# Copies of an input into token order: shared by two engines, then by three

## The chip, the cores and the metric

One core of one Trainium2 chip. The metric is device time in microseconds, the median of several runs. Times inside the kernel come from one profiled execution, counted from the start of its span. TensorE is PE in the profile, VectorE is DVE, ScalarE is ACT, GpSimd is POOL, and SyncE is SP.

## The reference

The input x has 8 images of 64 channels and 16 x 16 pixels, in float32. The kernel computes one block of a network:

```python
x = x + conv_ref(ln_c(x), ...)          # layer norm over channels, QKV, 5x5 depthwise and grouped
                                        # 1x1 convolution, ReLU linear attention, projection, batch norm
t = to_tokens(x)
t = t + ffn_ref(ln_t(t), ...)           # layer norm over channels, top 2 of 8 experts, GELU
x = from_tokens(t, x)
```

Only the start matters here: the layer norm's statistics over the 64 channels of each pixel, and the 192 rows of QKV that are made from the same pixels.

## The kernel before

**Layout.** Two images share the 128 partitions (64 channels each), so x arrives as X with 128 partitions and 1024 columns, four pairs of images by 256 pixels. SyncE brings it in two transfers of 512 columns each (lines 288 and 289, semaphores `x_in[0]` and `x_in[1]`), the first two of its queue. Everything that follows wants the pixels in another order, called token order: within each 512 columns, the pixels whose number leaves the same remainder by 4 stand together, as four quarters of 128 columns. `in_token_order(k, part)` gives target XP and source X of such a copy for half k: the target is contiguous, the source takes every sixteenth column of 32, four times over for each quarter. `pixel(j, rows)` (line 238) is the j-th group of 128 columns of XP, so groups 0 to 3 are the first half and 4 to 7 the second.

**The copies.** For each half, VectorE copies three quarters (`order_tokens`, line 582, instruction at line 584) and adds to `xp_v`; ScalarE copies the fourth (lines 404 and 406) and adds to `xp_s`. VectorE does the first half, then splits the depthwise weights into two parts (lines 595 and 596), then does the second half. On ScalarE the selection matrix SEL is rounded behind both copies (line 408). GpSimd at that time has done its memsets (lines 336 to 353), waits for the constants (line 356), sets a column of ones (line 357), and from line 360 waits for all four copies of RS before it makes the first two bands (line 363).

**What reads them.** TensorE's program is one list. It runs eight warm-up products on a tile of zeros (line 919; each is two passes in the profile, at line 911), then `turn_tokens(0)`, one more warm-up product, `turn_tokens(1)`, the centring of the QKV weights, four products of RS (selection matrix by depthwise weights), and the QKV products. `turn_tokens(k)` waits for VectorE's copy of half k, transposes its four groups (line 927), and waits for ScalarE's piece ahead of the fourth alone:

```python
pe.wait_ge(xp_v, k + 1)
for j in range(4 * k, 4 * k + 4):
    if j % 4 == 3:
        pe.wait_ge(xp_s, k + 1)
```

**What follows.** VectorE takes the statistics from the transposed tokens (line 590, sixteen instructions, four behind each two transposes) and works out the variance (lines 602 to 606, `var_ready`). ScalarE's queue holds, in this order, the copy of the centred weights (421), two copies of RS (418), the square root (426), the other two copies of RS, and its half of the scaling of QKV (413). VectorE makes the reciprocal deviation R1 with a Newton step (lines 610 to 615) and scales the other half of QKV (623). Then come transposes into QP (646 to 649), and TensorE's long run of convolution products as banded matrices (`band`), which ScalarE, VectorE and GpSimd fill. The tail of the kernel, attention and experts, isn't touched.

Of the kernel before, what the change touches and what calls it, by code (L numbers as in the profile page):

```python
# [22 lines left out]
ACT = mybir.ActivationFunctionType  # L23
# [46 lines left out]
def build(nc, x, w_qkv, w_dw, w_pw, w_proj, vectors, wg, w1, b1, w2, b2, consts, select, out):  # L70
    ctx = ExitStack()
    with ctx:  # L72
# [3 lines left out]
        def sem(name):  # L76
            return ctx.enter_context(nc.semaphore(name))
# [116 lines left out]
        x_in, dw_in = [sem("x_in_0"), sem("x_in_1")], sem("dw_in")  # L194
# [7 lines left out]
        rs_ready, rs_copied = sem("rs_ready"), sem("rs_copied")  # L202
        tokens_up, stats_done = sem("tokens_up"), sem("stats_done")
        wqc_ready, wqc_copied = sem("wqc_ready"), sem("wqc_copied")
        xp_v, xp_s = sem("xp_v"), sem("xp_s")
        var_ready, dev1_ready, r1_ready = sem("var_ready"), sem("dev1_ready"), sem("r1_ready")
        qkv_ready, scaled_v, scaled_s = sem("qkv_ready"), sem("scaled_v"), sem("scaled_s")
        qp_first, qp_ready = sem("qp_first"), sem("qp_ready")
# [20 lines left out]
        out_ready, stored, added = sem("out_ready"), sem("stored"), sem("added")  # L229
        v_chain = sem("v_chain")  # L230

        def in_token_order(k, part):

            pixels = slice(0, 3) if part == 0 else slice(3, 4)
            return (XP[:, 512 * k:512 * k + 512].rearrange("p (r q t) -> p r q t", q=4, r=4)[:, pixels],
                    X[:, 512 * k:512 * k + 512].rearrange("p (t q r) -> p r q t", q=4, r=4)[:, pixels])

        def pixel(j, rows):

            return XP[rows, 128 * j:128 * j + 128]  # L240
# [35 lines left out]
        def band_factors(g):  # L276

            return (band[:, g].rearrange("p d (x o) -> p (d x) o", o=I),
                    RS[:, g].rearrange("p d x -> p (d x)").unsqueeze(2).broadcast_to([128, DY * W, I]),
                    PW[:, g, :].unsqueeze(1).broadcast_to([128, DY * W, I]))  # L280
# [53 lines left out]
        @block.gpsimd  # L334
        def _(pool):
            pool.memset(WARM[:, :], 0.0).then_inc(warm_set, 1)
            pool.memset(IDT[:, :], 1.0).then_inc(ones_made, 1)
            pool.wait_ge(ones_made, 1)
            pool.affine_select(out=IDT[:, :], in_=IDT[:, :], pattern=[[1, 128]], compare_op=ALU.is_equal, fill=0.0,
                               base=0, channel_multiplier=-1).then_inc(ident_made, 1)  # L340
            pool.memset(CEN[:, :], 0.0).then_inc(ones_made, 1)
            pool.wait_ge(ones_made, 2)
            for h in range(2):
                same = slice(C * h, C * h + C)
                pool.memset(CEN[same, same], -1.0 / C).then_inc(ones_made, 1)
            pool.wait_ge(ones_made, 4)
            pool.affine_select(out=CEN[:, :], in_=CEN[:, :], pattern=[[1, 128]], compare_op=ALU.not_equal,
                               fill=1.0 - 1.0 / C, base=0, channel_multiplier=-1).then_inc(centre_made, 1)
            pool.memset(EPS1[:, :], LN_C_EPS).then_inc(pads_set, 1)
            pool.memset(HALF[:, :], -0.5).then_inc(pads_set, 1)  # L350
            pool.memset(EULER[:, :], float(np.e)).then_inc(pads_set, 1)
            pool.memset(SQ2[:, :, :, C:C + 1], LN_T_EPS).then_inc(pads_set, 1)
            pool.memset(KV[:, :, :, :], 0.0).then_inc(pads_set, 1)
            pool.wait_ge(pads_set, 5)

            pool.wait_ge(cst_in, 16)
            pool.tensor_copy(VM[:, :, :, :, :, HH].rearrange("p s h r b -> p (s h r) b"),
                             PAR.unsqueeze(1).broadcast_to([128, 8 * PAIRS, 2])).then_inc(ones_set, 1)

            pool.wait_ge(rs_copied, 4)  # L360
            pool.wait_ge(pw_in, 16)
            for g in range(ON_POOL):
                pool.tensor_tensor(*band_factors(g), ALU.mult).then_inc(band_p, 1)

            pool.wait_ge(vec_in, 16)
            pool.tensor_scalar(INV[:, 0, :], VEC[:, 3 * C:4 * C], BN_EPS, None, ALU.add).then_inc(bn_guarded, 1)
            pool.wait_ge(bn_guarded, 1)
            pool.tensor_tensor(INV[:, 1, 0:C // 2], INV[:, 0, 0:C // 2], HALF[:, 0:C // 2], ALU.pow).then_inc(inv_ready, 1)

            pool.tensor_tensor(INV[:, 1, C // 2:C], INV[:, 0, C // 2:C], HALF[:, C // 2:C], ALU.pow).then_inc(inv_ready, 1)  # L370


            def deviation(s):

                pool.wait_ge(v2_ready, s + 1)
                pool.tensor_tensor(SM[:, s, 1, :], SM[:, s, 0, :], HALF[:, 0:TILES], ALU.pow).then_inc(r2_ready, 1)  # L376

            def exponential(part):
                tiles = SOFTMAX_PARTS[part]
                pool.wait_ge(gap_ready, part + 1)  # L380
                pool.tensor_tensor(GAP[:, 1, tiles], EULER[:, tiles], GAP[:, 0, tiles], ALU.pow).then_inc(exp_ready, 1)  # L381

            deviation(0)
            deviation(1)
            deviation(2)
            exponential(0)
            deviation(3)
            exponential(1)

            s = PAIRS - 1  # L390
            pool.wait_ge(tokens_read, PAIRS)
            for e in range(E - 1):
                pool.wait_ge(y_read, E * s + e + 1)
                if e >= 1:
                    pool.wait_ge(added, e)
                pool.tensor_tensor(outs[:, s, :], outs[:, s, :], WY[:, e % 2, :], ALU.add).then_inc(added, 1)  # L396

        @block.scalar
        def _(act):
            act.dma_start(WDF[:, :], w_dw).then_inc(dw_in, 16)  # L400
            act.dma_start(SELF[:, :], select).then_inc(sel_in, 16)
            act.preload_act_table(ACT.Sqrt)
            act.wait_ge(x_in[0], 16)
            act.activation(*in_token_order(0, 1), ACT.Copy).then_inc(xp_s, 1)
            act.wait_ge(x_in[1], 16)
            act.activation(*in_token_order(1, 1), ACT.Copy).then_inc(xp_s, 1)
            act.wait_ge(sel_in, 16)
            act.activation(SEL[:, :], SELF[:, :], ACT.Copy).then_inc(sel_high, 1)

# [159 lines left out]
        def _(dve):  # L569
# [11 lines left out]

            def order_tokens(k):
                dve.wait_ge(x_in[k], 16)
                dve.tensor_copy(*in_token_order(k, 0)).then_inc(xp_v, 1)

            def statistics(k):
                for jp in (2 * k, 2 * k + 1):
                    dve.wait_ge(tokens_up, jp + 1)
                    for n in range(4):
                        i = dve.bn_stats(STATS[:, 4 * jp + n, :], PS[:, STATS_BANKS[jp], C * n:C * n + C])  # L590
                i.then_inc(stats_done, 1)

            order_tokens(0)
            dve.wait_ge(dw_in, 16)
            link(dve.tensor_copy(WD[:, :], WDF[:, :]))
            dve.tensor_tensor(WD[LOW:LOW + DX * I, :], WDF[LOW:LOW + DX * I, :], WD[LOW:LOW + DX * I, :].bitcast(F32),
                              ALU.subtract).then_inc(wd_split, 1)
            order_tokens(1)
            statistics(0)
            statistics(1)  # L600
# [308 lines left out]
        def _(pe):  # L909
# [11 lines left out]
            def turn_tokens(k):  # L921

                pe.wait_ge(xp_v, k + 1)
                for j in range(4 * k, 4 * k + 4):
                    if j % 4 == 3:
                        pe.wait_ge(xp_s, k + 1)
                    i = pe.transpose(PS[:, STATS_BANKS[j // 2], 128 * (j % 2):128 * (j % 2) + 128],  # L927
                                     pixel(j, slice(0, 128)), IDT[:, :])
                    if j % 2 == 1:
                        i.then_inc(tokens_up, 1)  # L930
# [22 lines left out]

            pe.wait_ge(ident_made, 1)
            turn_tokens(0)
            warm_up(1)
            turn_tokens(1)
            centre_weights()
            rs(0)
# [22 lines left out]
            for h in range(8):  # L982
                if h >= 4:
                    pe.wait_ge(conv_moved, h - 3)
                for q in (2, 1, 0) if h == 7 else (0, 1, 2):
# [11 lines left out]
                    for dy in (PAD, 0, 1, 3, 4):  # L997

                        first, last = max(0, PAD - dy), min(H, H + PAD - dy)
# [232 lines left out]
```

## Time and profile before

| what | value |
|---|---|
| median of 3 runs | 127.3 us (127.17 to 127.38) |
| the profiled execution | 127.27 us |
| its span, first to last instruction | 125.6 us |
| TensorE matmul busy | 120.7 us, 96% |
| TensorE weight load busy | 98.1 us, 78% |
| VectorE busy | 85.9 us, 68% |
| ScalarE busy | 84.6 us, 67% |
| GpSimd busy | 28.7 us, 23% |

A share of busy time is a mean over stages that are bound by different things. The stage that the diff touches lies between 3.8 and about 7 us. An instruction's length in the profile includes its start and end on the engine, so that instructions of one engine overlap a little: two that begin 0.21 us apart may each be 0.42 us long. Matmul ends are modelled, their begins are recorded.

### The profile page before, as it was taken

The numbers are of one execution on the slowest core, as the hardware profiler recorded it, in microseconds if no ns is written. First come the engines' busy times: TensorE is split into PE (matmuls) and PEld (weight loads), VectorE is DVE, ScalarE is ACT, GpSimd is POOL, SyncE is SP. The second block draws the span as 40 slices with busy tenths as digits, with TensorE's granted clock in tenths as the row PEclk, the third lists the DMA queues.
The fourth block names the chain that finished last, engine by engine and source line by source line (L and its number), as shares of the span: only waits on it lengthen the run. The fifth ranks groups of instructions, "written<-read, shape, count | busy, mean of one in ns | idle before, by whom it ended". The sixth has DMA issues, their size and how long they took to land.

```text
span 125.6 us, 2675 instructions
## 1 busy us (share of the span) xinstructions
PE 120.7 (96%) x916; PEld 98.1 (78%) x916; DVE 85.9 (68%) x273; ACT 84.6 (67%) x199; POOL 28.7 (23%) x35
## 2 busy tenths in 40 slices
PE   6999999999999999999999999999999999999990
PEld 6998899999999889897786786665866668666650
DVE  0789999999987887997985049991809155081552
ACT  4369999999973948159795597393782928739100
POOL 7007999600000000303280004000000000000681
PEclk9999999999999999999999999999999999999999
DMA  3789300000000000000000027039375100841001
GB/s 94 223 180 240 111 3 0 3 5 0 0 0 0 5 0 0 0 5 0 0 0 3 10 104 224 7 87 215 87 205 134 42 0 5 227 115 42 0 0 42
DMA packets 5078, 7.59 MB, mean 60 GB/s; under 512 B 1442, under 2 KB 3530, under 8 KB 5066
## 3 DMA queue, kind: packets, MB, share of 16 engines
q1 hardware_dynamic: 4832, 7.28, 22.0%
q10 hardware_dynamic: 234, 0.15, 0.4%
q8 instruction: 7, 0.11, 0.4%
q14 instruction: 5, 0.04, 0.1%
HBM read 6.84 MB, written 0.59 MB: 59 GB/s over the span
## 4 chain that ended last, share of the span: by engine, by line
PE 89%; DVE 3%; ACT 2%; issue 1%; POOL 1%; POOLq 1%; DVEq 0%
PE PS L911 57%; PE PS L1123 21%; PE PS L1015 3%; DVE MS L623 2%; PE PS L1021 2%; PE PS L927 1%; PE PS L1052 1%; POOL XP L396 1%; PE PS L1038 1%; PE PS L1079 1%; PE PS L975 1%; ACT RS L418 1%; PE PS L1082 1%; POOLq L72 1%; ACT MS L518 1%
## 5 line engine op out<-in xcount | busy, mean ns | idle before, releaser
L518 ACT ACTIVATE MS<-PS,B 128x512 f32<-128x512 f32 x48 | 28.9, 679 | 7.0 <-PE PS L911 7.0
L826 DVE SCALAR_TENSOR_TENSOR WY<-PS,B,BAND 128x256 f32<-128x256 f32 x32 | 14.4, 480 | 21.1 <-PE PS L1123 17.7
L911 PE MATMUL PS<-QP,BAND 128*128 128x120 f32 (+2 forms) x240 | 27.0, 275 | 0.2 <-DVE QP L646 0.2
L911 PEld LDWEIGHTS PS<-QP,BAND 128*128 128x128 f32 x240 | 26.9, 192 | 0.4 <-issue 0.4
L911 PE MATMUL PS<-XS,W1H 128*128 128x512 f32 x64 | 26.5, 414 | 0.0
L911 PE MATMUL PS<-XS,W1L 128*128 128x512 f32 x64 | 25.3, 396 | 0.0
L1123 PE MATMUL PS<-MS,W 128*64 128x256 f32 x192 | 22.3, 383 | 0.0
L1123 PEld LDWEIGHTS PS<-MS,W 128*64 128x64 f32 x192 | 13.2, 137 | 8.5 <-ACT MS L518 1.5
L436 ACT ACTIVATE BAND<-RS,PW 128x80 f32<-128x80 f32 x64 | 17.2, 429 | 0.0
L911 PEld LDWEIGHTS PS<-XS,W1H 128*128 128x128 f32 x64 | 12.0, 188 | 4.8 <-issue 0.9
L396 POOL TENSOR_TENSOR XP<-XP,WY 128x256 f32<-128x256 f32 x7 | 5.1, 727 | 41.1 <-DVE WY L826 40.2
L911 PEld LDWEIGHTS PS<-XS,W1L 128*128 128x128 f32 x64 | 12.1, 189 | 1.8
L376 POOL TENSOR_TENSOR SM<-SM,HALF 128x4 f32<-128x4 f32 x4 | 4.0, 1007 | 33.6 <-DVE SM L743 33.6
L832 DVE TENSOR_TENSOR XP<-XP,WY 128x256 f32<-128x256 f32 x25 | 10.5, 420 | 0.6 <-POOL XP L396 0.2
L579 DVE TENSOR_TENSOR BAND<-RS,PW 128x640 f32<-128x640 f32 x14 | 10.8, 807 | 0.0
L518 ACT ACTIVATE BAND<-PS,B 128x512 f32<-128x512 f32 x16 | 9.8, 698 | 0.0
L509 ACT ACTIVATE WT<-PS 16x256 f32<-16x256 f32 x4 | 1.5, 374 | 11.0 <-PE PS L1082 11.0
L1123 PE MATMUL PS<-BAND,W 128*64 128x256 f32 x64 | 7.6, 379 | 0.0
L1123 PEld LDWEIGHTS PS<-BAND,W 128*64 128x64 f32 x64 | 4.6, 137 | 2.3
L381 POOL TENSOR_TENSOR GAP<-EULER,GAP 128x8 f32<-128x8 f32 x2 | 3.3, 1636 | 12.0 <-DVE GAP L779 12.0
L649 DVE STREAM_TRANSPOSE QP<-MS 128x384 f32<-128x384 f32 x7 | 6.0, 858 | 0.0
L492 ACT ACTIVATE BAND<-PS 128x512 f32<-128x512 f32 x4 | 2.4, 597 | 4.9 <-PE PS L1038 4.9
(120 smaller groups left out, 168.6 us busy)
## 6 DMA issues: line engine op xcount, KB each, us to landing
BAND<-spread_dram SPq DMA_DIRECT2D x14, 256.0 KB, 4.6
W<-in_w_dram SPq DMA_DIRECT2D x3, 512.0 KB, 6.1
X<-in_x_dram SPq DMA_DIRECT2D x2, 256.0 KB, 3.2
BAND<-spread_dram SPq DMA_DIRECT2D x4, 128.0 KB, 2.9
out_dram<-XP SPq DMA_DIRECT2D x4, 128.0 KB, 1.7
VEC<-in_vectors_dram SPq DMA_DIRECT2D x1, 132.0 KB, 3.0
SELF<-in_select_dram ACTq DMA_DIRECT2D x1, 100.8 KB
WQ<-in_w_qkv_dram SPq DMA_DIRECT2D x2, 48.0 KB, 3.4
```

Of the source, the lines that this page charges most:

```text
L376: pool.tensor_tensor(SM[:, s, 1, :], SM[:, s, 0, :], HALF[:, 0:TILES], ALU.pow).then_inc(r2_ready, 1)
L381: pool.tensor_tensor(GAP[:, 1, tiles], EULER[:, tiles], GAP[:, 0, tiles], ALU.pow).then_inc(exp_ready, 1)
L396: pool.tensor_tensor(outs[:, s, :], outs[:, s, :], WY[:, e % 2, :], ALU.add).then_inc(added, 1)
L436: i = act.activation(band[:, g].rearrange("p d (x o) -> p o (d x)", o=I)[:, o], RS[:, g].rearrange("p d x -> p (d x)"), ACT.Copy, scale=PW ...
L518: act.activation(hidden(n), PS[:, h_bank(n), :], ACT.Gelu, bias=B1[:, k:k + 1]).then_inc(gelu_done, 1)
L579: dve.tensor_tensor(*band_factors(g), ALU.mult).then_inc(band_v, 1)
L649: dve.transpose(qp[:, 3 * h:3 * h + 3], head(h)).then_inc(qp_ready, 1)
L826: dve.scalar_tensor_tensor(out=WY[:, e % 2, :], in0=PS[:, bank, at:end], scalar=B2[:, e:e + 1], in1=WB[:, s % 2, e, :], op0=ALU.add, op1=A ...
L832: i = dve.tensor_tensor(outs[:, s, :], outs[:, s, :], WY[:, e % 2, :], ALU.add)
L911: return pe.matmul(PS[0:parts, bank, cols[0]:cols[1]], lhsT, rhs, start=start, stop=stop)
L1015: i = pe.matmul(PS[rows, CHAIN_BANK[s], 0:2 * KW], KR[:, s, r, rows], VM[:, s, half, r].rearrange("p b v -> p (b v)"), start=r == 0, stop= ...
L1123: i = pe.matmul(PS[C * b:C * b + C, bank, at:end], W2[:, KC * e + k, :], hidden(KC * (E * s + e) + k)[:, N * b:N * b + N], start=k == 0, s ...
```

## The change

A half is now copied in three pieces, by all three engines. In the first half VectorE takes quarters 0 and 1, GpSimd quarter 2 and ScalarE quarter 3. In the second half VectorE takes quarter 0, GpSimd quarter 1 and ScalarE quarters 2 and 3. GpSimd's copies stand behind its memsets and ahead of its wait for the constants. TensorE waits for GpSimd's piece ahead of the third transpose of the first half and the second of the second half, and for ScalarE's ahead of the fourth and the third.

```diff
-        xp_v, xp_s = sem("xp_v"), sem("xp_s")
+        xp_v, xp_s, xp_p = sem("xp_v"), sem("xp_s"), sem("xp_p")
...
-        def in_token_order(k, part):
-
-            pixels = slice(0, 3) if part == 0 else slice(3, 4)
+        def in_token_order(k, first, last):
+
+            pixels = slice(first, last)
...
             pool.wait_ge(pads_set, 5)
 
+            for k in range(2):
+                pool.wait_ge(x_in[k], 16)
+                pool.tensor_copy(*in_token_order(k, 2 - k, 3 - k)).then_inc(xp_p, 1)
+
             pool.wait_ge(cst_in, 16)
...
-            act.activation(*in_token_order(0, 1), ACT.Copy).then_inc(xp_s, 1)
+            act.activation(*in_token_order(0, 3, 4), ACT.Copy).then_inc(xp_s, 1)
             act.wait_ge(x_in[1], 16)
-            act.activation(*in_token_order(1, 1), ACT.Copy).then_inc(xp_s, 1)
+            act.activation(*in_token_order(1, 2, 4), ACT.Copy).then_inc(xp_s, 1)
...
-                dve.tensor_copy(*in_token_order(k, 0)).then_inc(xp_v, 1)
+                dve.tensor_copy(*in_token_order(k, 0, 2 - k)).then_inc(xp_v, 1)
...
-                    if j % 4 == 3:
+                    if j % 4 == 2 - k:
+                        pe.wait_ge(xp_p, k + 1)
+                    if j % 4 == 3 - k:
                         pe.wait_ge(xp_s, k + 1)
```

## Rows read from the trace of the kernel before

**Rows 1.** The page: busy time by engine, and the granted clock in 40 slices.
```profile
PE 120.7 (96%) x916; PEld 98.1 (78%) x916; DVE 85.9 (68%) x273; ACT 84.6 (67%) x199; POOL 28.7 (23%) x35
...
PEclk9999999999999999999999999999999999999999
```

**Rows 2.** The chain that ended last, in order of time: start, length, what.
```profile
7.83 1.03 ACT RS L418 x2
...
10.11 2.05 DVE MS L623 x6
...
13.52 27.02 PE PS L911 x240
```

**Rows 3.** TensorE in order of time: start us, length, line, operation, tiles, count.
```profile
1.05 3.78 PE L911 MATMUL PS<-WARM 128*128 128x128 f32 x16 [1.05 <-POOL WARM L336]
...
4.41 0.42 PE L911 MATMUL PS<-WARM 128*128 128x128 f32 x1
...
4.76 1.09 PE L927 MATMUL PS<-IDT,XP 128*128 128x128 f32 x4
...
6.07 1.00 PE L927 MATMUL PS<-IDT,XP 128*128 128x128 f32 x4
...
6.71 0.36 PE L927 MATMUL PS<-IDT,XP 128*128 128x128 f32 x1
6.91 0.49 PE L911 MATMUL PS<-WQ,CEN 128*128 128x192 f32 x2
7.10 2.03 PE L911 MATMUL PS<-WD,SEL 104*128 104x120 f32 x16
...
12.22 1.08 PE L975 MATMUL PS<-IDT,X 128*128 128x128 f32 x8 [0.29 <-DVE MS L623]
```

**Rows 4.** VectorE, ScalarE and GpSimd in order of time, around the copies.
```profile
3.81 0.81 DVE L584 COPY XP<-X 128x384 f32<-128x384 f32 x1 [3.81 <-DMA X<-in_x_dram]
4.54 0.20 DVE L595 CAST WD<-WDF 104x120 fp32r<-104x120 f32 x1
4.78 0.28 DVE L596 TENSOR_TENSOR WD<-WDF,WD 40x120 fp32r<-40x120 f32 x1
5.09 0.81 DVE L584 COPY XP<-X 128x384 f32<-128x384 f32 x1
...
3.81 0.43 ACT L404 ACTIVATE XP<-X 128x128 f32<-128x128 f32 x1 [0.71 <-DMA X<-in_x_dram]
4.74 0.42 ACT L406 ACTIVATE XP<-X 128x128 f32<-128x128 f32 x1 [0.50 <-DMA X<-in_x_dram]
5.08 0.41 ACT L408 ACTIVATE SEL<-SELF 104x248 fp32r<-104x248 f32 x1
...
2.65 0.59 POOL L353 MEMSET KV<- 128x576 f32 x1
6.10 0.29 POOL L357 COPY VM<-CST 128x64 f32<-128x64 f32 x1 [2.86 <-DMA CST<-in_consts_dram]
10.09 2.54 POOL L363 TENSOR_TENSOR BAND<-RS,PW 128x640 f32<-128x640 f32 x2 [3.69 <-ACT RS L418]
```

**Rows 5.** VectorE's statistics and ScalarE's queue in order of time.
```profile
5.82 2.18 DVE L590 BATCH_NORM_STATS2 STATS<-PS 128x6 f32<-128x64 f32 x16
...
8.56 0.18 DVE L606 SCALAR_TENSOR_TENSOR VAR<-VAR 128x16 f32<-128x16 f32 x1
8.78 0.31 ACT L426 ACTIVATE DEV<-VAR,EPS 128x16 f32<-128x16 f32 x1
8.99 1.01 ACT L418 ACTIVATE RS<-PS 128x480 f32<-128x480 f32 x2
```

**Rows 6.** Other instructions whose lengths bound the new ones; the fourth has min/median/max.
```profile
L396 POOL TENSOR_TENSOR XP<-XP,WY 128x256 f32<-128x256 f32 x7 | 5.1, 727 | 41.1 <-DVE WY L826 40.2
L832 DVE TENSOR_TENSOR XP<-XP,WY 128x256 f32<-128x256 f32 x25 | 10.5, 420 | 0.6 <-POOL XP L396 0.2
...
13.05 5.46 POOL L368 TENSOR_TENSOR INV<-INV,HALF 128x32 f32<-128x32 f32 x1
...
L579 DVE TENSOR_TENSOR BAND<-RS,PW x14: 798/806/823, 14.3 to 32.5; 128x640 f32<-128x640 f32 x14
```

## Prediction, made before the changed kernel was built

> **What bounds the kernel now.** I read the page's busy times first: TensorE works 96% of the span [rows 1], so a change elsewhere counts only where TensorE, or what it feeds, was waiting. The chain of waits, in order of time, then shows where: from the start to 7.8 us it lies on TensorE itself; from 7.83 us it passes to ScalarE's copies of RS, through the deviation and its Newton step to VectorE's scaling of QKV at 10.11, and back to TensorE at 13.52 us, whose 240 passes then run for 27.02 us almost without a gap [rows 2]. So a shift of the head of the kernel is worth, at the end, just what it moves that start at 13.52.
>
> **The head, pass by pass.** TensorE's own order of time [rows 3] shows 16 warm-up passes, then the four token transposes of the first half at 4.76, two warm-up passes, the four transposes of the second half at 6.07, then the centred weights at 6.91 and RS. Warm-ups and transposes begin about 0.21 us apart: of the four transposes at 6.07, 1.00 us long together, the last begins at 6.71; the same form at 12.22 us needs (1.08 - 0.27)/7 = 0.12 us. The head therefore runs at the lower of the two clock levels (1.2 GHz) and what follows 6.9 us at the higher, although the granted clock reads full throughout [rows 1], so that I trust the spacing. The last warm-up pass began at 4.41 [rows 3], so its slot was over at 4.41 + 0.21 = 4.62; the first transpose began at 4.76. **TensorE lost 0.14 us there**, and the reason is VectorE's copy of three quarters, 3.81 + 0.81 = 4.62 [rows 4], plus 0.14 us from its end to the first pass. The second half is different: VectorE's copy ends at 5.09 + 0.81 = 5.90, which with 0.14 gives 6.04, and the slot of TensorE opens only at 6.07. There the copies were just covered.
>
> **First half, costed.** VectorE copies 256 columns in place of 384. Bounds: 0.42 us, the 128x256 addition [rows 6], and 0.81, no saving. Two thirds of 0.81 is 0.54; with some fixed part I take 0.59, the row of the same copy being the nearest. It ends at 4.40, and 4.40 + 0.14 = 4.54 is before the slot at 4.62: of the 0.22 us saved, 0.14 moves TensorE and the rest hides under the last warm-up. ScalarE's piece is unchanged (4.24). GpSimd is done with its memsets at 2.65 + 0.59 = 3.24 [rows 4] and waits for the input like the others. Its copy of 128 columns isn't in the trace: the nearest row is its own copy of 64 columns, 0.29 us [rows 4]; the 128x256 addition on GpSimd took 0.73 [rows 6]. I take 0.45 between 0.29 and 0.73, nearer to the copy. It ends at 3.85 + 0.45 = 4.30 (4.14 to 4.58). The third transpose begins at 4.62 + 2 x 0.21 = 5.04 and wants it by 4.90: hidden, with 0.6 us to spare. The two more waits in TensorE's queue are passed while the array works through earlier passes; I cost them at nothing, 0.05 each if that cover is gone.
>
> **Second half, costed.** VectorE's weight steps move up by 0.22 (4.54 to 4.32, 4.78 to 4.56), its copy starts at 4.87 and takes, for 128 columns, about 0.35 (0.27, a third, to 0.42): it ends at 5.22 in place of 5.90. ScalarE copies 256 columns from 4.74; between 0.42 (no growth) and 0.84 (twice the row) I take 0.65, so 5.39. The selection matrix queued behind it ends near 5.75 in place of 5.49 and is first needed by RS at 7.10 [rows 3]: hidden. GpSimd's second piece starts at 4.76 and ends at 5.21 (5.05 to 5.49). TensorE, now 0.14 early, wants the first of these by 5.93 - 0.14 = 5.79 and the others later. So everything is early, but TensorE has passes to run until 5.93: the 0.68 us that VectorE saves here moves no transpose. On GpSimd the ones column (6.10, waits for the constants) and the bands behind it (from 10.09) [rows 4] stand behind copies that are over by 5.5: nothing.
>
> **What the 0.14 is worth.** The ten passes from the first transpose to the last take 10 x 0.21 and would end at 6.76 in place of 6.90. If the clock still rises near 6.9, the 0.14 us of centred-weight work that is drawn forward runs at the lower level and is worth half, 0.07 us. If the rise comes earlier with the work, it is worth 0.14. I take 0.07, because the sixteen warm-ups alone, 3.78 us of unbroken passes, hadn't raised it and nothing before 4.6 us changes. On the clock, the Trainium skill, "TensorE: Matmul & The Clock Gate", "What's actually happening", says that the gate follows how busy the array has been and that its look at it runs free of the kernel's start; the first half of that would favour 0.14, the second 0.07.
>
> **Behind it.** VectorE's sixteen statistics run back to back from 5.82 to 8.00 [rows 5]. They now start when the first two transposes are out, at about 5.30, but the last four need the last transposes, about 6.95; they end near 7.55 and the variance at about 8.3 in place of 8.74, a gain of 0.45 on VectorE. ScalarE can't use it: the deviation stands in its queue behind the second RS copy. That pair starts at 7.83, the second 0.46 later; a successor can start 0.45 after that [rows 5], at 8.75, and the deviation did start at 8.78. So 0.03 comes from the variance, and all else from RS, which moves with TensorE. The QKV product follows RS on TensorE and moves alike, so the scaling at 10.11 comes 0.07 to 0.10 earlier: I take 0.08. The transposes into QP and the bands stand behind the scaling or behind the RS copies on their engines and move with it. **Sum: -0.08 us at 13.52 and at the end.** The profiled execution takes 127.27 us, 1.67 around its span of 125.6; it becomes 127.19. The median of three is 127.30, 0.03 higher: 127.2.
>
> **Rivals.** (a) *The clock rises with the work*: 0.14 + 0.02 = 0.16, 127.1. For it: the array is busier by that gap; against: the gap is small. (b) *Nothing arrives*: VectorE's copy is not shorter, or the scaling was held by something that doesn't move; 127.3. For it: 0.81 us for 384 columns is dear beside 0.81 for a 640-column product [rows 6], so the cost of the strided read is not understood. (c) *GpSimd is late, the other side*: TensorE transposes in order, so a late quarter stops all behind it, in the second half already at the second transpose. Let D be GpSimd's copy. If VectorE's copy goes ahead of it and keeps it out until 4.40, the second piece ends at 4.40 + 2D, and it breaks even with before where that plus 0.14 meets the second transpose of before, 6.28: D = 0.87. At D = 0.73 the first half alone stalls, 4.40 + 0.73 + 0.14 = 5.27 against 5.04, which eats the gain and 0.09 more, 127.4; at D = 1.27, GpSimd's 640-column product [rows 4], the second transpose comes at 7.08, 0.80 late: 127.7 to 128.1. Against: D = 0.29 for 64 columns is 0.59 for 128 in proportion, and VectorE's products ran between 0.80 and 0.82 us [rows 6], from 14.3 to 32.5 us, the first of them beside a long power of GpSimd (13.05, for 5.46 us), the last not. The Trainium skill, "SBUF — State Buffer", "Who interferes with whom", has such copies of VectorE in a two-port mode shut GpSimd out for a whole instruction, whichever comes first; by that rule GpSimd's piece would end at 4.85 in my sum, still before 4.90, and if GpSimd came first VectorE's would end at 4.89, and the first transpose at 5.03. That order costs 0.27 at the head, or 0.13 at the full clock: 127.4 to 127.6.
>
> **How the numbers follow.** The forecast (0.08 saved) 0.52; (a) 0.20; (b) 0.16; (c) 0.12. About 0.2% (0.25 us) can be told from no change here, the three runs of before lying 0.21 apart. The forecast, (a) and (b) all fall within that; only the scatter of the measurement, or a term beyond its bound, carries them out: faster 0.12. Of (c) a little over half is past 0.2%: slower 0.08. Same 0.80. The range runs from 126.95, (a) less half the runs' spread and a little, to 127.45, which takes in (b) and the milder half of (c).
>
> **What would show it.** Right: the first transpose at about 4.62, VectorE's first copy near 0.59, GpSimd's near 0.45 and over before 4.9; the second transposes from about 5.93; the statistics' end earlier by some 0.4 but the deviation only by 0.1; the long run of passes beginning at 13.4. Wrong: a gap between the second and third transpose, or GpSimd's copy above 0.8; the second transposes not before 6.07; a rise of the clock at another place by more than 0.2 us, which would outweigh every term of the sum; or a head that moves and a tail that doesn't.

## The result, and the profile of the changed kernel

The changed kernel takes 126.91 us in the median of 9 runs (126.56 to 127.25) against 127.40 for the kernel before in 9 runs: a ratio of 0.996 (95% interval 0.9947 to 0.9972), 0.36 to 0.67 us faster. The forecast was 127.2, 0.08 us faster, with a range from 126.95: the sign was right, the size was six times too small and the time fell just under the range. The kernel before, too, came out 0.10 us above the 127.30 of the three runs that the forecast started from, so that the gain was missed by more than the time shows. The profiled execution took 127.05 us.

The chain that ended last, in order of time (start, length, what), now has the rows that answer to [rows 2] 0.27 to 0.29 us earlier, at 7.54, 9.84 and 13.24; the long run of passes is 27.02 us as before:

```profile
7.54 1.03 ACT RS L422 x2
...
9.84 2.05 DVE MS L627 x6
...
13.24 27.02 PE PS L915 x240
```

TensorE in order of time, to set beside [rows 3]:

```profile
4.62 1.06 PE L933 MATMUL PS<-IDT,XP 128*128 128x128 f32 x4
5.47 0.63 PE L915 MATMUL PS<-WARM 128*128 128x128 f32 x2
5.90 0.88 PE L933 MATMUL PS<-IDT,XP 128*128 128x128 f32 x4
6.62 0.49 PE L915 MATMUL PS<-WQ,CEN 128*128 128x192 f32 x2
```

The first transposes begin at 4.62, where the slot opens, and the second at 5.90, both as forecast. But the second four are 0.88 us long together, where they were 1.00: the clock rose while they ran, at 6.46 us by the trace's record of the granted clock, in place of 6.89. VectorE, ScalarE and GpSimd, beside [rows 4, 5]:

```profile
3.92 0.39 DVE L588 COPY XP<-X 128x256 f32<-128x256 f32 x1 [3.92 <-DMA X<-in_x_dram]
4.21 0.44 DVE L599 CAST WD<-WDF 104x120 fp32r<-104x120 f32 x1
4.69 0.28 DVE L600 TENSOR_TENSOR WD<-WDF,WD 40x120 fp32r<-40x120 f32 x1
5.00 0.44 DVE L588 COPY XP<-X 128x128 f32<-128x128 f32 x1
5.36 2.36 DVE L594 BATCH_NORM_STATS2 STATS<-PS 128x6 f32<-128x64 f32 x16
...
8.29 0.18 DVE L610 SCALAR_TENSOR_TENSOR VAR<-VAR 128x16 f32<-128x16 f32 x1
...
4.88 0.65 ACT L410 ACTIVATE XP<-X 128x256 f32<-128x256 f32 x1 [0.53 <-DMA X<-in_x_dram]
...
8.51 0.31 ACT L430 ACTIVATE DEV<-VAR,EPS 128x16 f32<-128x16 f32 x1
...
4.04 0.54 POOL L358 COPY XP<-X 128x128 f32<-128x128 f32 x1 [0.79 <-DMA X<-in_x_dram]
4.91 0.40 POOL L358 COPY XP<-X 128x128 f32<-128x128 f32 x1 [0.34 <-DMA X<-in_x_dram]
```

The reader is to see four things. x landed at 3.92, 0.11 us later than in the trace of before. VectorE's half copy took 0.39, not 0.59, but its weight cast 0.44 in place of 0.20. The variance ends at 8.47, the deviation starts at 8.51: VectorE's chain and TensorE's are level again, as they were at 8.74 and 8.78 in [rows 5]. And the sixteen statistics, 2.18 us back to back in [rows 5], take 2.36: the ninth starts at 6.57, just behind the second transpose of the second half (over at 6.53), so that TensorE's passes now sit inside VectorE's chain as well. These two traces alone explain 0.22 us of the total (127.27 to 127.05), not 0.49.

### The profile page after: what moved, and what is told of

It reads as the page before. It is cut to its first block, busy times and chain, and to the rows that moved or that the text cites. A ratio compares the mean times of both kernels' runs of the same rounds, so it can differ in the third digit from the quotient of the medians.

```text
span 125.3 us, 2677 instructions
## 1 busy us (share of the span) xinstructions
PE 120.4 (96%) x916; PEld 98.0 (78%) x916; DVE 85.5 (68%) x273; ACT 84.8 (68%) x199; POOL 30.5 (24%) x37
## 4 chain that ended last, share of the span: by engine, by line
PE 88%; DVE 3%; POOL 3%; ACT 2%; issue 2%; POOLq 1%; DVEq 0%
PE PS L915 57%; PE PS L1129 19%; PE PS L1021 3%; POOL XP L400 2%; DVE MS L627 2%; PE PS L1027 2%; PE PS L1058 1%; PE PS L933 1%; PE PS L1044 1%; PE PS L1085 1%; PE PS L981 1%; ACT RS L422 1%; PE PS L1088 1%; POOLq L72 1%; ACT MS L522 1%
## 5 line engine op out<-in xcount | busy, mean ns | idle before, releaser
L374 POOL TENSOR_TENSOR INV<-INV,HALF 128x32 f32<-128x32 f32 x1 | 6.2, 6205 | 0.0
```

## Experiments: which half, and which engine

Three theories stood at this point. A: the clock's rise falls at another moment in each execution, and where it is early TensorE waits for the second half's copies. B: the gain is the gap ahead of the first transpose, and x often lands later. C: filling that gap makes the clock rise earlier. Four kernels ran against the kernel before, 127.42 us in their company (25 runs).

**The first half alone.**

```diff
-            for k in range(2):
-                pool.wait_ge(x_in[k], 16)
-                pool.tensor_copy(*in_token_order(k, 2 - k, 3 - k)).then_inc(xp_p, 1)
+            pool.wait_ge(x_in[0], 16)
+            pool.tensor_copy(*in_token_order(0, 2, 3)).then_inc(xp_p, 1)
...
-                dve.tensor_copy(*in_token_order(k, 0, 2 - k)).then_inc(xp_v, 1)
+                dve.tensor_copy(*in_token_order(k, 0, 2 + k)).then_inc(xp_v, 1)
```

(ScalarE's second piece and TensorE's waits follow.)

> The change in the first half alone; the second half is copied as before (VectorE three quarters, ScalarE one). Theory A: the clock's rise falls at another moment in each execution, between about 3.6 and 7 us; where it falls early, TensorE is through its passes sooner and waits for the second half's copies, so that most of the gain is the second half's. Then this run keeps 0.15 to 0.20 us of the 0.49. Theory B: the rise is always near 6.5 to 6.9 as in the two traces, and the gain is the gap ahead of the first transpose, larger in most executions than in the trace because x lands later: this run keeps 0.35 us or more. Theory C: filling that gap makes the clock rise earlier: this run keeps all of it too, and its trace shows a rise before 6.9.

Measured: 127.15 us, ratio 0.9982 (0.9971 to 0.9993), 0.23 us by the ratio: half of the gain. It is nearest to A; C, which wants all of it, falls, and B is at the end of the interval. The clock rose at 5.62 us in this run's trace, earlier than 6.9 as C had it; whether the change does that is taken up below.

**The second half alone.**

```diff
-            for k in range(2):
-                pool.wait_ge(x_in[k], 16)
-                pool.tensor_copy(*in_token_order(k, 2 - k, 3 - k)).then_inc(xp_p, 1)
+            pool.wait_ge(x_in[1], 16)
+            pool.tensor_copy(*in_token_order(1, 1, 2)).then_inc(xp_p, 1)
...
-                dve.tensor_copy(*in_token_order(k, 0, 2 - k)).then_inc(xp_v, 1)
+                dve.tensor_copy(*in_token_order(k, 0, 3 - 2 * k)).then_inc(xp_v, 1)
```

(TensorE's waits follow.)

> The change in the second half alone; the first half is copied as before. Theory A: 0.2 to 0.35 us faster than before, more than the first half alone. Theories B and C: no gain (within 0.1 us), since in the trace of before the second transposes begin where TensorE has its slot and not where the copies end.

Measured: 127.09 us, 0.9975 (0.996 to 0.999), 0.32 us. B and C fall: the half that I had costed at nothing is worth as much as the other. This run's own trace took 127.29 us and is one of its slower executions: the clock rose at 6.91 us there and the deviation started at 8.73, behind the RS copies.

**No copy on GpSimd.**

```diff
-            for k in range(2):
-                pool.wait_ge(x_in[k], 16)
-                pool.tensor_copy(*in_token_order(k, 2 - k, 3 - k)).then_inc(xp_p, 1)
...
-            act.activation(*in_token_order(0, 3, 4), ACT.Copy).then_inc(xp_s, 1)
+            act.activation(*in_token_order(0, 2, 4), ACT.Copy).then_inc(xp_s, 1)
...
-                dve.tensor_copy(*in_token_order(k, 0, 2 - k)).then_inc(xp_v, 1)
+                dve.tensor_copy(*in_token_order(k, 0, 2)).then_inc(xp_v, 1)
```

(TensorE waits for ScalarE's piece ahead of the third transpose of each half.)

> The change without GpSimd: in both halves VectorE and ScalarE copy two quarters each. All theories: as fast as the change within 0.1 us (0.35 to 0.55 faster than before). If GpSimd's share of the port with VectorE matters (VectorE's weight cast took 0.44 us in the changed kernel and 0.20 before), the cast is back at 0.20 and the second copy ends up to 0.2 us sooner, worth 0.05 us at most. If GpSimd's help is needed, this run is 0.1 us or more slower than the change.

Measured: 126.95 us, 0.9961 (0.9946 to 0.9975): the same as the change. GpSimd's help isn't what makes it faster. Its trace, VectorE in order of time, has the cast back at 0.21, and its second copy, of two quarters, took 0.40 us where the change's one quarter beside GpSimd took 0.44:

```profile
3.92 0.39 DVE L585 COPY XP<-X 128x256 f32<-128x256 f32 x1 [3.92 <-DMA X<-in_x_dram]
4.22 0.21 DVE L596 CAST WD<-WDF 104x120 fp32r<-104x120 f32 x1
4.47 0.28 DVE L597 TENSOR_TENSOR WD<-WDF,WD 40x120 fp32r<-40x120 f32 x1
4.90 0.40 DVE L585 COPY XP<-X 128x256 f32<-128x256 f32 x1 [0.15 <-DMA X<-in_x_dram]
```

The second copy waits 0.15 us for the second transfer of x, so that a VectorE that is free sooner doesn't gain more here.

**No warm-up product between the halves.**

```diff
-            warm_up(1)
             turn_tokens(1)
```

> The changed kernel without the one warm-up product between the two halves' transposes (two passes, 0.43 us at the lower clock). It filled the time in which the copies of the second half were awaited. Theory A: where the clock rises late TensorE is the bound there and this saves 0.2 us more, where it rises early it saves nothing: 0.05 to 0.15 us faster than the change in the median. Theory B: 0.2 us faster than the change. Theory C (the clock follows how busy TensorE is): a later rise and no gain or a loss.

Measured: 126.88 us, 0.995 (0.9931 to 0.9968). Against the change the difference is 0.03 by medians and 0.1% by ratios, with intervals that overlap: too little to tell A's 0.05 to 0.15 from B's 0.2. C wanted a later rise, and in this run's trace it came at 4.79. The trace says more. TensorE is through the head early and waits for VectorE's second copy:

```profile
4.62 0.70 PE L933 MATMUL PS<-IDT,XP 128*128 128x128 f32 x4
5.59 0.66 PE L933 MATMUL PS<-IDT,XP 128*128 128x128 f32 x4 [0.27 <-DVE XP L588]
...
8.24 2.87 PE L915 MATMUL PS<-WQC,XP 64*128 64x192 f32 x32
...
13.15 1.12 PE L915 MATMUL PS<-QP,BAND 128*128 128x128 f32 x8 [0.21 <-DVE QP L650]
```

The QKV product begins at 8.24, 0.53 us before the change's trace (8.77), yet the first convolution pass at 13.15 is only 0.09 sooner than there (x landed 0.16 us later in it, at 4.08). So A was incomplete: TensorE's lead doesn't arrive, and something else decides. In this trace the chain runs through VectorE's statistics and variance to the deviation.

## Experiments: VectorE's chain against TensorE's

Theory D took A's place: the deviation waits for two chains, VectorE's (copies, weight split, copies, statistics, variance) and TensorE's (transposes, weights, RS, and ScalarE's two RS copies, which stand ahead of the deviation in its queue). The first hangs on when x lands, the second on when the clock rises. The kernel before ran at 127.32 us beside these (19 runs).

**Shorter statistics in the kernel before**, with no copy and no pass changed:

```diff
-                        i = dve.bn_stats(STATS[:, 4 * jp + n, :], PS[:, STATS_BANKS[jp], C * n:C * n + C])
+                        i = dve.bn_stats(STATS[:, 4 * jp + n, :], PS[:, STATS_BANKS[jp], C * n:C * n + (8 if k == 0 else C)])
```

> The kernel before, with the statistics of the first half taken over 8 of the 64 channels (eight instructions shorter by about 0.055 us each, 0.45 us in all); copies, transposes and TensorE's passes are untouched. Theory D: in most executions VectorE's chain (copies, statistics, variance) decides when the deviation starts, 4.97 us after x lands, and TensorE's chain (transposes, weights, RS, ScalarE's RS copies) equals it only where the clock rises as late as in the trace of before, 6.9 us. Then this run is 0.25 to 0.4 us faster than before. Theory A (TensorE waits for the copies, VectorE's statistics have slack): under 0.05 us.

This kernel leaves 56 of the 64 channels of the first half's pixels out of the statistics, so that its output is another. Measured: 127.06 us, 0.9973 (0.9962 to 0.9984), 0.34 us faster by the ratio. D holds and A falls: VectorE's chain decides in the kernel before, though in the trace that the prediction rests on it had only 0.03 us to give. The sixteen statistics took 1.76 us in this run's trace against 2.18 [rows 5]. That execution, 127.58 us, was the longest of the seven because x landed late, at 4.53; counted from there, the first convolution pass begins after 9.27 us, where the kernel before needs 9.70 (table below).

**TensorE's chain later, in the changed kernel:**

```diff
             turn_tokens(1)
+            warm_up(1)
             centre_weights()
```

> The changed kernel with one more warm-up product (two passes: 0.43 us at the lower clock, 0.21 at the higher) between the second transposes and the centred weights, so that TensorE's chain alone is later. Theory D: hidden where the clock rises early, paid where it rises late: 0.0 to 0.15 us slower than the change in the median, still 0.3 or more faster than before. Theory A: paid in full, 0.2 to 0.43 us slower than the change.

Measured: 127.12 us, 0.9975 (0.9962 to 0.9989): 0.32 us faster than before by the ratio, 0.2 slower than the change by medians. That lies at the edge between D's 0.15 and A's 0.2 and decides nothing; D put it too low. In its trace the clock rose at 6.52, the late case, and all of it is paid: the deviation starts at 8.71 in place of 8.51.

**No GpSimd copy and no warm-up between:**

```diff
-                pool.tensor_copy(*in_token_order(k, 2 - k, 3 - k)).then_inc(xp_p, 1)
...
-            warm_up(1)
             turn_tokens(1)
```

(VectorE and ScalarE copy two quarters each of every half, as in the kernel without GpSimd's copy.)

> Two edits that did well, together: no copy on GpSimd (two quarters each for VectorE and ScalarE) and no warm-up product between the halves' transposes. Theory D: VectorE's chain is 0.05 to 0.1 us shorter than in the change (its weight cast isn't held up by GpSimd) and TensorE's is relieved where the clock rises late: 0.55 to 0.65 us faster than before, about 0.1 faster than the change. Theory A: the same as the change without that warm-up product.

Measured: 126.79 us, 0.9951 (0.9938 to 0.9964), 0.62 us faster than before. It and the kernel without the warm-up product alone have the lowest ratios, 0.1% under the change; the intervals overlap, so that neither is shown to be faster than the change.

**The kernel before again**, twice, and the changed kernels again:

> The kernel before, unchanged, for one more trace. Theory D: the moment at which the clock rises is another one than 6.89 us although nothing was changed, and the first convolution pass begins 9.7 us after x lands (13.52 - 3.81 in the first trace) wherever the clock rises. If the rise is a matter of what TensorE does in the head, it falls at 6.9 again.

> The kernel before a third time. Theory D: the first convolution pass begins 9.7 us after x lands (9.71 and 9.69 in the first two traces), also where the clock rises earlier than 6.3 us.

> The changed kernel once more, for its trace. Theory D: where the clock rises before about 6 us, the first convolution pass begins 9.0 to 9.15 us after x lands, 0.6 sooner than in the kernel before; where it rises later, TensorE's chain is the later one and the first pass begins near 13.2 us or after, whenever x lands. The deviation starts within 0.05 us of the variance in the first case.

> The changed kernel a third time. As for the run before it: theory D ties the first convolution pass to x's landing where the clock rises early, and to the rise where that is late. A rise within 0.1 us of 6.46 in both would speak for theory C, in which the head's own activity sets the rise.

> The changed kernel without the warm-up product between the halves, again. Both kernels without that product showed a rise at 4.8 us. If the rise follows from its absence, it falls within 0.1 us of 4.8 again; if it is chance, elsewhere.

Each was one execution with a trace. All eight traces that the case turns on, in us (x lands: start of VectorE's first copy; rise: start of the trace's record of the granted clock at 2.4 GHz, as the spacing of the passes has it too):

| trace | x lands | rise | variance ends | deviation starts | first convolution pass | total |
|---|---|---|---|---|---|---|
| before | 3.81 | 6.89 | 8.74 | 8.78 | 13.52 | 127.27 |
| before, again | 3.73 | 6.36 | 8.66 | 8.70 | 13.43 | 127.22 |
| before, once more | 3.79 | 4.98 | 8.71 | 8.75 | 13.48 | 127.29 |
| change | 3.92 | 6.46 | 8.47 | 8.51 | 13.24 | 127.05 |
| change, again | 3.84 | 7.27 | 8.45 | 8.85 | 13.61 | 127.42 |
| change, once more | 3.85 | 5.15 | 8.21 | 8.25 | 12.98 | 126.74 |
| no warm-up between | 4.08 | 4.79 | 8.39 | 8.42 | 13.15 | 126.92 |
| no warm-up between, again | 3.72 | 5.47 | 8.22 | 8.26 | 12.98 | 126.78 |

In all eight the total is the first convolution pass plus 113.75 to 113.81: the head's shift arrives in full. The kernel before starts that pass 9.69 to 9.71 us after x lands, with a rise at 4.98 as at 6.89. Its trace with the early rise, TensorE, then VectorE and ScalarE, shows why an earlier clock gives it nothing:

```profile
4.75 0.73 PE L927 MATMUL PS<-IDT,XP 128*128 128x128 f32 x4
5.32 0.39 PE L911 MATMUL PS<-WARM 128*128 128x128 f32 x2
5.94 0.66 PE L927 MATMUL PS<-IDT,XP 128*128 128x128 f32 x4 [0.23 <-DVE XP L584]
...
5.08 0.81 DVE L584 COPY XP<-X 128x384 f32<-128x384 f32 x1
5.80 2.18 DVE L590 BATCH_NORM_STATS2 STATS<-PS 128x6 f32<-128x64 f32 x16
...
7.35 1.03 ACT L418 ACTIVATE RS<-PS 128x480 f32<-128x480 f32 x2
8.75 0.31 ACT L426 ACTIVATE DEV<-VAR,EPS 128x16 f32<-128x16 f32 x1 [0.37 <-DVE VAR L606]
```

TensorE waits 0.23 us for the second copy; VectorE's statistics run back to back from 2.01 us after x lands, as in [rows 5]; ScalarE has both RS copies done at 8.38 and waits 0.37 us for the variance. That wait is absent from [rows 5], where the RS copies covered it. The changed kernel with an early rise:

```profile
3.85 0.39 DVE L588 COPY XP<-X 128x256 f32<-128x256 f32 x1 [3.85 <-DMA X<-in_x_dram]
...
4.93 0.36 DVE L588 COPY XP<-X 128x128 f32<-128x128 f32 x1
5.29 2.19 DVE L594 BATCH_NORM_STATS2 STATS<-PS 128x6 f32<-128x64 f32 x16
...
8.25 0.31 ACT L430 ACTIVATE DEV<-VAR,EPS 128x16 f32<-128x16 f32 x1 [0.32 <-DVE VAR L610]
```

The deviation starts 4.40 us after x lands, against 4.96: 0.56 us, of which 0.21 is gained up to the start of the second copy (1.08 us after x lands, before 1.29) and 0.35 by that copy itself: of its 0.45 us saved (0.36 in place of 0.81) 0.10 is lost again, because the statistics begin at its end, where before they began 0.09 ahead of it. What they wait for is, as far as the times tell, no longer the copy: they start at 5.29 in three traces (the change's second and third, and the second without the warm-up product), with x landing at 3.84, 3.85 and 3.72, and TensorE's second transpose is over at 5.25 or 5.26 in all three. So an x that lands as early as that gives the changed kernel nothing more: TensorE's slot at 4.62 sets the start. In the change's first trace, with x at 3.92, it was still the copy (5.00 + 0.44 = 5.44, the statistics at 5.36). Theory D's tie of VectorE's chain to x's landing holds strictly for the kernel before alone.

And the changed kernel with the latest rise, VectorE, then TensorE and ScalarE. The passes of the centred weights and RS came at the lower clock, and the statistics waited as well:

```profile
5.29 1.15 DVE L594 BATCH_NORM_STATS2 STATS<-PS 128x6 f32<-128x64 f32 x8
6.57 1.15 DVE L594 BATCH_NORM_STATS2 STATS<-PS 128x6 f32<-128x64 f32 x8
...
6.75 0.75 PE L915 MATMUL PS<-WQ,CEN 128*128 128x192 f32 x2
...
7.93 1.03 ACT L422 ACTIVATE RS<-PS 128x480 f32<-128x480 f32 x2
8.85 0.31 ACT L430 ACTIVATE DEV<-VAR,EPS 128x16 f32<-128x16 f32 x1
```

With the early rise the ninth statistic started at 6.36; here it starts at 6.57, behind the second transpose of the second half (over at 6.54), and the variance ends at 8.45, 0.24 us later. It then waits 0.40 us for RS; the execution took 127.42 us, nothing gained. Counted from x's landing to the first convolution pass, the change takes 9.13 us with the rise at 5.15, 9.32 at 6.46 and 9.77 at 7.27, against 9.69 to 9.71: it was worth 0.57, 0.38 and nothing, and the median lies between the first two. The last is one execution, and none of the kernel before has so late a rise to set beside it. C is refuted: the same kernel rose at 6.46, 7.27 and 5.15 us, and the unchanged one at 6.89, 6.36 and 4.98. Both first traces without the warm-up product rose at 4.8, the third at 5.47; the absence of a product whose place is behind the fourth transpose, which begins after 5.0, can't have caused a rise at 4.8.

## Why the prediction was wrong

- *TensorE's gap of 0.14 us, and the first transposes at 4.62*: right in every trace of the change.
- *The costs of the pieces*: VectorE's half copy 0.39 in place of 0.59; GpSimd's 0.54 and 0.40 around the 0.45; ScalarE's 0.65 as taken. None decided; GpSimd was over by 4.6 in time for the third transpose at 5.05, and rival (c) didn't come. That VectorE's second copy starts 1.08 us after x lands, as in the sum (4.87 - 3.81 = 1.06), is luck: the first copy was 0.20 shorter than costed, and the cast 0.23 longer, which the sum left at its old length.
- *"The 0.68 us that VectorE saves here moves no transpose"*: true for the trace of before, and wrong for the kernel. With a rise at 4.98 TensorE does wait for that copy, 0.23 us. And in the kernel before the statistics start from it.
- *"ScalarE can't use it", so that "0.03 comes from the variance"*: **the step that failed.** It had found the gain, 0.45 us on VectorE, and let it end behind ScalarE's RS copies, because in the trace the RS copies and the variance came within 0.03 us of each other. That tie belonged to one execution with a late rise. In the others the RS copies are early and the deviation waits for the variance; the shorter statistics, 0.34 us faster, showed it without touching a copy. The prediction's own sign was a statistics' end about 0.4 us earlier with a deviation only 0.1 earlier: in the change's first trace they came 0.28 and 0.27 earlier than in [rows 5], in the one with the early rise both about 0.5. Where the rise is late the step holds: with the rise at 7.27 the variance waits 0.40 us for RS.
- *"If the clock still rises near 6.9"*: I asked whether the change would move the rise, and never whether the rise would be elsewhere by itself. In one unchanged kernel it fell at 6.89, 6.36 and 4.98. The prediction did name a rise at another place by more than 0.2 us as a sign of being wrong, and the first trace shows it (6.46). The Trainium skill, "TensorE: Matmul & The Clock Gate", "What's actually happening", which I had quoted for the smaller value, says of just this that the gate's look at the array isn't tied to the kernel's start; the traces agree, and its consequence is a spread of the rise over executions, not a fixed time. The same section of the Trainium skill puts that spread at 500 ns to either side; three executions of the unchanged kernel already lie 1.9 us apart, and the measurement decides. Rival (a), 127.1 by a rise that follows the work, was the wrong mechanism too.
- *The sum* took -0.08 us. Measured: -0.49, of two halves that by themselves give 0.23 and 0.32.

What sets the moment of the rise in an execution (4.77 to 7.27 us over all fourteen traces, where theory A had taken 3.6 to 7), and why x lands between 3.72 and 4.53 us over the traces, stays open. So does how much of a later TensorE chain is hidden, on which the run with one more warm-up product was inconclusive.

## What to carry to other kernels

When two chains meet within a few hundredths of a microsecond, the trace can't say which one binds: ask what each hangs on (here a transfer's landing and the clock's rise), let each move by what other executions show, and cost a saving on either chain in both cases. A stage that runs at the lower clock in the one trace at hand hides waits that other executions have; a second trace of the unchanged kernel would have shown this one. Before a third engine is brought in, try the split over the two that are there already: here it gave the same.

## What the runs showed of the hardware

VectorE's copy of three quarters took 0.80 or 0.81 us wherever it ran, of two quarters 0.38 to 0.40: a third less work in half the time. The Trainium skill, "VectorE: DVE Perf Modes", "What auto-detection actually checks", wants the outermost dimensions of source and destination both even or equal for the mode that uses both ports. In the traces' operand patterns the destination is one run of 256 or 384 columns and the source's outermost dimension counts the quarters, so that two quarters meet that (2 and 256) and three don't (3 and 384); these lengths agree. I hadn't looked for it and had scaled 0.81 by two thirds.

GpSimd's copies and VectorE's work hold each other up. GpSimd's first copy, begun 0.12 us behind VectorE's, took 0.54 us; its second, begun ahead of VectorE's, 0.40. VectorE's copy of one quarter took 0.28 with GpSimd quiet and 0.35 to 0.51 beside it. In the change the cast began at 4.21 and ended at 4.65 us, just behind GpSimd's copy (4.04 to 4.58); without that copy it took 0.21. With the second half alone the subtraction, which has two inputs, met GpSimd's copy instead; VectorE, then GpSimd:

```profile
4.71 0.49 DVE L599 TENSOR_TENSOR WD<-WDF,WD 40x120 fp32r<-40x120 f32 x1
...
4.65 0.41 POOL L357 COPY XP<-X 128x128 f32<-128x128 f32 x1 [1.40 <-DMA X<-in_x_dram]
```

It took 0.49 in place of 0.28 and ended 0.14 us behind that copy. The Trainium skill, "SBUF — State Buffer", "Who interferes with whom", has it so for both kinds, and the traces agree; the price here was about 0.2 us on VectorE, and splitting without GpSimd avoids it.
